# A graph-network kernel: the second layer's sum pass gathers by chunk into a ring, the fused weights move into it, and semaphores are cleared one stage later

**Trace summary.** How to read it: one execution, slowest core, us unless ns; L and a number is a source line. 1 busy time by engine, 2 the same in 40 slices (tenths; PEclk the granted TensorE clock), 3 DMA queues, 4 the chain that set the end, 5 groups by cost and what they waited for, 6 DMA issues and landing times. The chain is left out here.

```text
span 4843.4 us, 93740 instructions
## 1 busy us (share of the span) xinstructions
PE 3350.8 (69%) x21392; PEld 2889.5 (60%) x21393; DVE 3190.0 (66%) x8151; ACT 2440.3 (50%) x5530; POOL 3359.9 (69%) x3552
## 2 busy tenths in 40 slices
PE   4888888887433333333667777777696888888886
PEld 2666666666333333333457767667565777777775
DVE  5888888887533333333577777777666667766767
ACT  3666666664200000000467777777635566666664
POOL 4777777774677777777577777777522777777773
PEclk8555555555665556555789999999898788888887
DMA  5333333331111211111356666666522333333332
GB/s 120 87 86 86 86 86 86 86 86 45 49 52 52 53 52 52 52 52 52 94 166 186 182 184 182 183 185 183 159 74 39 75 80 79 79 80 80 80 80 69
DMA packets 367934, 464.86 MB, mean 96 GB/s; under 512 B 104804, under 2 KB 271191, under 8 KB 367828
## 3 DMA queue, kind: packets, MB, share of 16 engines
q0 software_dynamic: 109184, 229.49, 20.5%
q1 hardware_dynamic: 253364, 232.62, 15.6%
q10 hardware_dynamic: 5280, 1.58, 0.1%
HBM read 330.15 MB, written 134.06 MB: 96 GB/s over the span
## 5 line engine op out<-in xcount | busy, mean ns | idle before, releaser
L843 POOL DMA_INDIRECT e_G<-dr_tab,src_idx x832 | 810.1, 974 | 276.8 <-issue 253.2
L843 POOL DMA_INDIRECT s_G<-dr_tab,src_idx x832 | 787.0, 946 | 270.6 <-issue 265.5
L843 POOL DMA_INDIRECT v_G<-dr_tab,src_idx x832 | 791.7, 952 | 261.8 <-issue 249.9
L843 POOL DMA_INDIRECT m_G<-dr_tab,src_idx x832 | 785.8, 944 | 265.2 <-issue 245.6
L1774 PE MATMUL s_OUT<-s_G,s_S 128*128 128x131 f32 x1664 | 396.5, 431 | 678.0 <-DMA s_G<-dr_tab,src_idx 650.4
L1774 PEld LDWEIGHTS s_OUT<-s_G,s_S 128*128 128x128 f32 x1664 | 367.3, 331 | 707.0 <-DMA s_G<-dr_tab,src_idx 672.9
L1743 DVE TENSOR_TENSOR ACC<-ACC,s_OUT 128x131 f32 x832 | 242.5, 291 | 671.4 <-PE s_OUT L1774 567.6
L1730 ACT COPY s_G<-s_ends 128x16 f32 (+1 forms) x104 | 21.7, 210 | 1024.8 <-PE s_OUT L1774 1005.2
L1246 PE MATMUL e_OUT<-e_RH,e_S 128*128 128x144 f32 x1664 | 512.3, 476 | 1.9 <-DVE e_RH L1132 1.9
L1917 DVE TENSOR_TENSOR ACC<-ACC,m_OUT 128x256 f32 x832 | 347.2, 417 | 221.8 <-PE m_OUT L1975 122.1
L1246 PEld LDWEIGHTS e_OUT<-e_RH,e_S 128*128 128x128 f32 x1664 | 405.3, 327 | 35.1 <-DVE e_RH L1132 18.2
(11 more groups left out here) (353 smaller groups left out, 8127.6 us busy)
## 6 DMA issues: line engine op xcount, KB each, us to landing
dr_ends<-m_XB SPq DMA_DIRECT2D x416, 256.0 KB, 3.2
e_LR<-dr_row_loc SPq DMA_DIRECT2D x104, 256.0 KB
m_MS<-dr_row_start SPq DMA_DIRECT2D x104, 256.0 KB
v_LR<-dr_row_loc SPq DMA_DIRECT2D x104, 256.0 KB
e_G<-dr_tab,src_idx POOLq DMA_INDIRECT x832
s_G<-dr_tab,src_idx POOLq DMA_INDIRECT x832
m_G<-dr_tab,src_idx POOLq DMA_INDIRECT x832
v_G<-dr_tab,src_idx POOLq DMA_INDIRECT x832
```

Of the source, the lines that this page charges most:

```text
L843: pool.indirect_dma_start(out=out, out_offset=None, in_=table, in_offset=bass.IndirectOffsetOnAxis(ap=g["src_idx"][:, step:step + 1], axis ...
```

**Old kernel.**

| | before |
| --- | --- |
| time, median of 3 | 4845.96 us (4839.98 to 4847.85) |
| profiled execution: time, span | 4845.19 us, 4843.4 us |
| TensorE busy | 3350.8 us (69%) |
| VectorE busy | 3190.0 us (66%) |
| ScalarE busy | 2440.3 us (50%) |
| GpSimd busy | 3359.9 us (69%) |
| build stage, by the first gather of the pass behind it | 0 to 93.1 us |
| sum pass, first gather to last addition | 1276.8 to 2340.7 us |

**Reference program.**

```python
x = feature * jax.lax.rsqrt(deg_out)[:, None]
agg = jax.ops.segment_sum(x[src], dst, num_segments=N)
agg = agg * jax.lax.rsqrt(deg_in)[:, None]
h = agg @ W + b
...
out = jnp.concatenate([h, out], axis=-1) @ W_post + b_post
out = out @ W_lin + b_lin
```

**Change tried.** The sum pass gathers each chunk once, 784 with padding, into a ring of 16 groups of eight. A row of slot numbers, which TensorE loads into registers for every group, tells each step's matmul where its chunk lies. SyncE waits for the gathers of a group, by constants in the first twelve groups and by counts loaded from a row behind them, and raises one semaphore for TensorE. The two extra columns are gone; the index of the last rows is made from the counts of edges at the head of the moments pass. The fused weights are made by TensorE and ScalarE at the head of the sum pass instead of the build's tail. The build turns one more matrix per block of 128 chunks, for the list of sources by chunk. A stage's semaphores are cleared by SyncE at the head of the next stage, and the blocks of clears are gone.

```diff
+PICKS = -(-CHUNKS // GROUP)
+PICKED = PICKS * GROUP
+RING = 16
+SETTLED = 12
...
+    sb("chunk_src", [P, PICKED], I32)
+    sb("rows", [65, SPAD], I32)
+    g["tile_row"], g["slot_row"] = g["rows"][0:1, :], g["rows"][32:33, :]
+    g["pick_row"] = g["rows"][64:65, 0:4 * GROUPS]
...
+def load_slots(nc, engine, g, lo):
+    _, vals = nc.values_load_multi_w_load_instructions(
+        g["slot_row"][:, bass.ds(lo, GROUP)], engines=[engine], min_val=0, max_val=RING * GROUP - 1,
+        skip_runtime_bounds_check_because="the row holds the low bits of the chunks' numbers")
+    return vals
...
+def load_picks(nc, engine, g, k):
+    _, vals = nc.values_load_multi_w_load_instructions(
+        g["pick_row"][:, 4 * k:4 * k + 4], engines=[engine], min_val=16 * GROUP, max_val=16 * GROUP * GROUPS)
+    return vals
...
 class Semaphores:
-    def __init__(self, nc, ctx, prefix):
-        self.nc, self.ctx, self.prefix, self.all = nc, ctx, prefix, []
+    def __init__(self, nc, g, prefix):
+        self.nc, self.g, self.prefix, self.all = nc, g, prefix, []
+        self.held = ExitStack()
     def __call__(self, name):
-        self.all.append(self.ctx.enter_context(self.nc.semaphore(self.prefix + name)))
+        self.all.append(self.held.enter_context(self.nc.semaphore(self.prefix + name)))
         return self.all[-1]
-    def clear(self):
-        with self.nc.Block() as block:
-            @block.sync
-            def _(sp):
-                for s in self.all:
-                    sp.sem_clear(s)
+    def retire(self):
+        if self.g["retired"] is not None:
+            self.g["retired"].held.close()
+        self.g["retired"] = self
+def clear_retired(g, sp):
+    if g["retired"] is not None:
+        for s in g["retired"].all:
+            sp.sem_clear(s)
...
+                sp.dma_start(by_chunk[:, 0:whole, :], src[0:whole * P * P].rearrange("(k p e) -> p k e", p=P, e=P)).then_inc(by_chunk_in, 16)
+                sp.dma_start(by_chunk[0:FULL - whole * P, whole, :],
+                             src[whole * P * P:FULL * P].rearrange("(p e) -> p e", e=P)).then_inc(by_chunk_in, 16)
+                sp.dma_start(by_chunk[FULL - whole * P:CHUNKS - whole * P, whole, 0:TAIL], src[FULL * P:E].unsqueeze(0)).then_inc(by_chunk_in, 16)
...
-                turned_in(1, len(batch(1)))
-                for q in range(1, BATCHES + 1):
-                    if q < BATCHES:
-                        turned_in(q + 1, len(batch(q + 1)) + (1 if q + 1 == BATCHES else 0))
-                    act.wait_ge(w_product, q + 1)
-                    width = len(batch(q))
-                    if q == BATCHES:
-                        nc.scalar.activation(g["W3"][:, D:D + 1], ps_t[:, 2, 4 * P - 3:4 * P - 2], ACT.Copy, scale=SLOPE)
-                        nc.scalar.activation(g["b3"][:, D:D + 1], ps_t[:, 2, 4 * P - 2:4 * P - 1], ACT.Copy, scale=SLOPE)
-                        nc.scalar.activation(g["b_fused"][:], ps_t[:, 2, 4 * P - 1:4 * P], ACT.Identity, bias=b_lin[:])
-                    nc.scalar.copy(g["WF"][:, batch(q).start:batch(q).stop, :], ps_t[:, 2, 0:width * D].rearrange("p (u d) -> p u d", d=D)).then_inc(w_done, 1)
-                act.wait_ge(w_done, BATCHES + 1)
+                act.wait_ge(w_done, 1)
+                act.wait_ge(weights_in, 16 * len(weight_loads))
...
+                    ins = V.tensor_copy(slots[32:33, h * HALF:(h + 1) * HALF], ps_c[32:33, h, 0:HALF])
+                then(ins)
+                V.tensor_scalar(g["tile_row"][:], tile_f[:], float(TILES - 1), None, ALU.min).then_inc(consts, 1)
+                last_chunks = ps_c[64:65, :, 0:HALF].rearrange("o h (k s) -> o h k s", s=GROUP)[:, :, :, GROUP - 1]
+                for r in range(4):
+                    for h, width in enumerate((HALF // GROUP, GROUPS - HALF // GROUP)):
+                        lo = h * (HALF // GROUP)
+                        ins = V.tensor_scalar(ready[64:65, r, lo:lo + width], last_chunks[:, h, 0:width], float(GROUP * (4 - r)), None, ALU.add)
+                ins.then_inc(readied, 1)
...
+                dve.wait_ge(readied, 1)
+                V.tensor_single_scalar(g["slot_row"], slots[32:33, :], RING * GROUP - 1, op=ALU.bitwise_and).then_inc(readied, 1)
+                V.tensor_scalar(g["pick_row"].rearrange("o (k r) -> o r k", r=4), ready[64:65], 5, 7,
+                                ALU.logical_shift_right, ALU.logical_shift_left).then_inc(readied, 1)
+                dve.wait_ge(by_chunk_in, 16 * 3)
+                V.tensor_copy(by_chunk_f[:], by_chunk[:]).then_inc(readied, 1)
...
+                    wide = slice(k * P, min((k + 1) * P, PICKED))
+                    V.tensor_copy(g["src_idx"][:, cols], ps_t[:, k % 2, 2 * P:3 * P])
+                    ins = V.tensor_copy(g["chunk_src"][:, wide], ps_t[:, k % 2, 3 * P:3 * P + wide.stop - wide.start])
...
-                    for j, m in enumerate((locp[:, k, :], key[:, k, :], ef[:, k, 0:P])):
+                    for j, m in enumerate((locp[:, k, :], key[:, k, :], ef[:, k, 0:P], by_chunk_f[:, k, :])):
...
-                pe.wait_ge(weights_in, 16 * len(weight_loads))
-                for q in range(1, BATCHES + 2):
-                    if q <= BATCHES:
-                        turn_weights(q, [WP[:, k, :] for k in batch(q)] + ([g["W3"][:, 0:D]] if q == BATCHES else []))
-                    if q >= 2:
-                        fuse(q - 1)
-                pe.wait_ge(w_done, BATCHES + 1)
-        sem.clear()
+        sem.retire()
...
-def sum_pass(nc, g, table, ACC):
+def sum_pass(nc, g, table, ACC, w):
     name = "s_"
-    AC = D + 3
+    AC = D + 1
     PER = 3
+    LAG = -(-(TILES - 1) // GROUP)
     with ExitStack() as ctx:
-        sem = Semaphores(nc, ctx, name)
-        G = ctx.enter_context(nc.sbuf_tensor(name + "G", [P, 2, GROUP, AC], F32))
+        sem = Semaphores(nc, g, name)
+        G = ctx.enter_context(nc.sbuf_tensor(name + "G", [P, RING * GROUP, AC], F32))
         S = ctx.enter_context(nc.sbuf_tensor(name + "S", [P, 2, GROUP, P], F32))
-        steps = ctx.enter_context(nc.sbuf_tensor(name + "steps", [P, SPAD], I32))
-        ends = ctx.enter_context(nc.sbuf_tensor(name + "ends", [P, SPAD, 2], F32))
         OUT = ctx.enter_context(nc.psum_tensor(name + "OUT", [P, 2, 3, 512], F32))
         NODES = ctx.enter_context(nc.psum_tensor(name + "NODES", [P, P], F32))
-        gathered = g["gathered"]
-        base = g["rows_gathered"][:]
+        FUSED = ctx.enter_context(nc.psum_tensor(name + "FUSED", [P, 512], F32))
+        WL = ctx.enter_context(nc.sbuf_tensor(name + "WL", [P, D], F32))
+        WT = ctx.enter_context(nc.sbuf_tensor(name + "WT", [P, 4, P], F32))
+        b_post = ctx.enter_context(nc.sbuf_tensor(name + "b_post", [P, 1], F32))
+        b_lin = ctx.enter_context(nc.sbuf_tensor(name + "b_lin", [P, 1], F32))
+        b_l = ctx.enter_context(nc.sbuf_tensor(name + "b_l", [P, 1], F32))
+        BATCHES = -(-PNA_PARTS // 4)
+        picked = g["picked"]
+        weights_in = sem("weights_in")
+        w_turned = sem("w_turned")
+        wt_in = sem("wt_in")
+        w_product = sem("w_product")
+        w_done = sem("w_done")
+        arrived = sem("arrived")
         stood = sem("p_stood")
         start = sem("start")
-        numbered = sem("numbered")
-        ends_made = sem("ends_made")
-        ends_in = sem("ends_in")
         nodes_in = sem("nodes_in")
         s_done = sem("s_done")
         mm_done = sem("mm_done")
         acc_done = sem("acc_done")
+        def batch(q):
+            return range(4 * q, min(4 * (q + 1), PNA_PARTS))
         with nc.Block() as block:
             @block.gpsimd
             def _(pool):
-                for k in range(GROUPS):
-                    wait(pool, mm_done, k - 1)
-                    for s in range(GROUP):
-                        gather_step(g, pool, table[:, :], G[:, k % 2, s, 0:D], k * GROUP + s, gathered[k % 2])
-                    if k == 0:
-                        pool.iota(steps[:], pattern=[[1, SPAD]], base=1, channel_multiplier=0).then_inc(numbered, 1)
+                for j in range(PICKS):
+                    wait(pool, picked[j % 4], 16 * GROUP * (j // 4))
+                    wait(pool, mm_done, j - RING + LAG + 1 if j >= RING else 0)
+                    for c in range(j * GROUP, (j + 1) * GROUP):
+                        pool.indirect_dma_start(out=G[:, c % (RING * GROUP), 0:D], out_offset=None, in_=table[:, :],
+                                                in_offset=bass.IndirectOffsetOnAxis(ap=g["chunk_src"][:, c:c + 1], axis=0)).then_inc(picked[j % 4], 16)
             @block.scalar
             def _(act):
-                act.wait_ge(ends_made, 2)
-                def body(k, i, b):
-                    wait_alone(act, mm_done, k - 1, stood)
-                    nc.scalar.copy(G[:, b, :, D + 1:AC], ends[:, bass.ds(k * GROUP, GROUP), :]).then_inc(ends_in, 1)
-                in_groups_of_two(act, body)
```

(138 more changed lines are left out.)

72 lines of the change are left out of this document (33 added, 39 removed).

**After the run.** The kernel now needs 1.8% less time.

The kernel after the change takes 4759.22 us (median of 8, 4757.36 to 4764.14) against 4846.11 us before on the same chips: ratio 0.9823, 95% interval 0.9813 to 0.9834, 87 us less. The profiled execution has a span of 4755.9 us against 4843.4 us.

The account below looks back on a forecast made before the run. The prediction took the sum pass to be bound by GpSimd's issue of row gathers. It summed 60 (gathers) + 6 (build) + 14 (clears) - 2 (moments pass's head) = 78 us saved, giving 4768 us, range 4748 to 4788.

Parts of the forecast that it names:

- fewer gathers: Sum pass: 784 chunks gathered instead of 832 steps; 48 gathers fewer at 1.27 us each are worth about 60 us.
- Moved work in the build: Build's tail: fused weights' 8.6 us leave it; added transpose, copies and small VectorE work return some 3; about 6 net.
- Clears: Eight places: about 240 clears, 0.076 us each and 0.6 us fixed, take 18 us; moving them should gain 14 us.
- the deduction: Next stages' starts: some moved clears delay the first loads, so 14 us of the clears' 18 us are gained.
- The moments pass's head: Start of the moments pass: new VectorE work should hide behind four-buffer gathers; 2 us of loss allowed.

**Why the prediction was right, and where its terms were off.**

The forecast was 4768 us, within 4748 to 4788; measured were 4759.2 us. Its core holds, but the closeness owes something to luck, since errors cancelled: a gain of 14 us that it had not seen and one of 22 us that it had put at 14, against a loss of 12 us that it had put at 2.

**The main cause: fewer gathers.** The forecast said that the sum pass is paced by GpSimd's issue, so that 48 gathers fewer are worth about 60 us. With 48 gathers added back to the kernel after the change the time rose by 57.7 us, two thirds of the 86.9 us that the change gained. TensorE waits longer in that pass than it works (584.9 us idle, 381.5 us busy), and the gathers keep their distance of 1.25 us, so register loads, slot addresses and the fused weights beside them cost nothing that shows.

**The sum pass gained 14 us more, which the forecast missed.** It divided the pass's idle time by its gathers and took the mean of 1.27 us for the pace. The pace was 1.25 us, and nearly all of the rest were seven gaps of about 3 us, one every 112 gathers, 12.5 us more than at that pace. With four buffers instead of two and all 832 gathers, the kernel before took 4832.0 us, 14.5 us less, and the gaps were gone; with the ring of 16 groups they are gone too. What makes them stays open. A mean over a pass hid a second, separate cost.

**Moved work in the build: right.** About 6 us net were forecast. The build's last instruction ends at 87.0 us on the mean of three traces with the old build (85.7 to 89.0) and at 82.0 us on the mean of five with the new one (81.3 to 83.1): about 5 us.

**Clears: right in kind, too small.** From two gaps the forecast made 0.076 us a clear, 18 us for about 240 of them, took off 4 us for the first loads that a later stage would delay, and counted 14. With the blocks of clears put back the time rose by 22.4 us. The step that failed was the deduction: the gaps between stages, summed over the eight places where one ends and the next begins, are 18.4 us shorter with the clears moved, near the 18 us before it, and behind the build the gap fell from 3.5 to 0.6 us, just what 38 clears were to cost. The count was low as well: the trace before has 265 clears. The other 4 of the 22.4 us can't be placed from the traces.

**The moments pass's head: wrong.** The forecast held that the new VectorE work there hides behind gathers with four buffers and allowed 2 us. It cost about 12: the first gather took 13.9 us instead of 1.07 us, and GpSimd, which paces that pass too, never got the time back. It was not the duration of the new work (made to wait for the clear, all of it ran in 4.3 us beside gathers of 0.94 us) but its first cast standing in VectorE's queue right behind the clear of the accumulator, a memset of 12,544 columns. In the kernel before, the instruction behind the clear was a scan that waits for TensorE. Three runs settle it. One cast added there in the kernel before made the gather 13.9 us long and the program 12.3 us slower. Making the new work wait for the clear's own semaphore brought the gather back to 1.06 us. And with the clear in seven pieces only the gather beside the last piece, the one with the cast behind it, was held, to 2.34 us. It is not any instruction behind any clear: where a copy into PSUM stands right behind a clear, in the sum pass, the gathers took 0.94 to 0.96 us. The same wait in the first attention pass took its gather of 7.67 us to 0.94 us, a loss that the kernel before already had; both waits together gave 4742.1 us, 17.1 us less than the change without them.

The Trainium skill (SBUF — State Buffer, Who interferes with whom) states that casts and tensor_scalar can take the port pair that VectorE shares with GpSimd, that whoever issues first keeps it for the whole instruction, and that a VectorE instruction with at most one SBUF input outside the two-port modes does not contend. The traces agree on which operation holds the gather: with the waits eight gathers of the moments pass ran in 0.94 to 0.97 us beside the clear, which has no input. They go beyond it on how long: in the kernel before with the cast added, the gather was held 12.8 us before the cast's row of 0.16 us began. That it is the port pair which holds it, no run here shows.

**Summed up.** 57.7 for the gathers, 22.4 for the clears, 14.5 for the double buffer's gaps and 5 for the build, less 12.3 for the held gather, are 87 us, against 86.9 measured. By the intervals of the runs each of the four measured differences is good to some 6 or 7 us either way, so that the sum closes so well is partly luck. The second attention pass is 3.5 us longer in the trace; it took 1052.0 to 1059.4 us over the eight traces though its work is the same in all of them, so no cause can be read from that.

**What to carry to other kernels.**

Where one engine's issue paces a pass, count its instructions: each one saved is worth its full distance from the next, here 1.25 us, and work of other engines beside them costs nothing that shows, as long as it does not hold that engine up. Take that distance from the median of starts, not from a sum of idle time, and look at the outliers by themselves. Work "hidden" on VectorE can still stop GpSimd: keep casts and tensor_scalar from standing in the queue right behind a long clear while gathers start. A wait for the clear did it here; another order is untested.

**What was not expected of the hardware.**

- A cast of 0.16 us queued behind a clear of 10.5 us held a gather until the cast was done (13.90 us against 1.07 us), and gathers beside the same clear with nothing queued ran in 0.94 to 0.97 us.
- With two buffers GpSimd lost about 1.8 us every 112 gathers with no wait named in the trace; with four buffers it lost none. The cause stays open.
- A block that only clears semaphores cost 0.9 to 3.6 us at a stage's end: put back, it made the gap behind the build 3.6 us instead of 0.6 us, and the one behind the sum pass 1.5 us instead of 0.5 us.
